# Two ScalarE steps placed elsewhere in a fused attention and routed expert kernel: base rows, keys' high part and one sign pass

## The chip, the cores and the metric

The kernel runs as one program on one core of a Trainium2 chip. The metric is device microseconds of that core; before the change three runs took 601.32 us (median), 597.29 and 603.12.

## The reference, cut to what matters

`x` is (8, 256, 512) and the context has the same shape. A layer norm without weights gives the queries; keys and values are the context itself. Attention runs over the channel axis, with 8 heads for each of 8 batch entries, that is 64 heads of 32 rows and 512 columns, and a logit factor from the integer `klen` of each batch entry.

```
s    = SCALE * log(klen)                          # one per batch entry
attn = softmax(s * einsum('bhdq,bhdk->bhqk', qh, kh))
x    = x + einsum('bhqk,bhdk->bhdq', attn, vh)
```

Behind it stands a second layer norm, whose result `y` goes through an expert layer with 64 experts of hidden size 128. The token chooses one expert from signs of the up weights (first the best of 8 clusters, then the best of its 8 experts), and only that expert counts:

```
hidden = relu((rmsnorm(y) * w) @ sign(up[e]).T * up_scale[e])
x      = x + y + (hidden @ sign(down[e]).T) * down_scale[e] * output_scale[e]
```

## The kernel before, in words

The kernel has two blocks. In each, every engine has its own program in an order written out by hand, and semaphores tie them together.

**Attention block.** The 2048 rows form 16 groups of 128 rows (4 heads of 32 rows each); a group is worked as two pairs of heads, p = 0 and p = 1. `body` runs four pairs, with the first and last passes unrolled around a loop. Queries and keys are split into a high and a low float16 part. GpSimd writes the two parts of the queries (`prep_q`, L949 to L962; the low part is L961). VectorE writes those of the keys into `parts[:, 2]` (`k_high`, L770 to L776) and `parts[:, 3]` (`k_low`, L778 to L784), two groups ahead, in the body of p = 1; the power of two that scales them comes from `k_powers`. SP then copies the parts into a stacked layout of 96 rows with six transfers of 128 KB (`load_stacks`, L497 for queries and L501 for keys). The stacks of group g + 1 are read by TensorE at the end of the body of (g, p = 0), in `scores_q` (L554).

TensorE makes scores twice: once with queries on the partitions (L554), for the row maxima that VectorE takes (L794) and turns into a row with `max_rows` (L574), and once with keys on the partitions (L588), for the exponentials of ScalarE (L676). `copy_rows` (L668) on ScalarE copies the row of maxima of the next pair into the stack, after which TensorE can make that pair's second scores. `values` (L609) multiplies the exponentials with the values, with ones beside them for the denominators. `evacuate` (L689) takes the result out.

SP runs one queue in order. After the six stack transfers it issues the next group's inputs (L487), the residual rows (L513), the values (L508), and the denominators of p = 1, 4 KB (L364, `collect_den`). VectorE inverts the denominators at the end of the body of p = 0 (`invert`, L403). SP writes them to HBM and reads them back spread over the partitions (L375, L379, `spread_inverses`), stores a finished group's norm (L386), collects the denominators of p = 0 (L364), and then issues the stacks two groups ahead (L497). GpSimd waits for the spread inverses, adds the residual (L428, L431), normalizes the finished group (`ln2`, `norm_y`) and prepares queries.

Beside this the expert weights' signs are taken. ScalarE loads 512 KB of up weights in each pair (`load_up`, L656) and takes their signs (L693). In the body of p = 1, between the third exponential and the fourth, it takes the signs of 512 KB of down weights (`signs_down`, L472), copies the row, and issues the load of the next down weights (`load_down`, L468).

**Expert block.** After the routing, tokens are gathered by expert into 32 tiles of 128 rows in blocks of 32, and `body_slots` runs four tiles a pass. Per tile t, TensorE turns the gathered rows (L1172) and multiplies with the expert's up signs (L1181) and, two tiles later, down signs (L1193). ScalarE writes the high part of the next tile's input (`split_high`, four instructions, L1277), the high part of the inner values (`hidden_high`, L1286) and the base row, which is the gathered row times a scale plus a bias per partition (`residual`, L1295), in the order split of t + 1, inner values of t, base row of t + 1. VectorE's order is the low part of t + 1 (`split_low`, L1475), the two steps of the inner values of t (L1485, L1490), the scaling of t - 2 and the sum with its base row (L1507, L1511), and the low part of the inner values of t (L1497). GpSimd gathers rows (L1547) and scatters results (L1556). In `residual` the wait is for results of an earlier tile and for the gather:

```
wait(act, gathered[tile.slot], 16 * tile.slot_turn + 16)
wait(act, res_ready, t - 3)
```

Of the kernel before, what the change touches and what calls it, by code (L numbers as in the profile page):

```python
# [28 lines left out]
ALU = mybir.AluOpType  # L29
ACT = mybir.ActivationFunctionType  # L30
# [4 lines left out]
B, C, L = 8, 256, 512  # L35
# [52 lines left out]
def build(nc, x, ctx_k, ctx_v, klen, up_h, dn_h, us_h, ds_h, os_h, w_h, ident_h, cst_h, out,  # L88
          inv_d, ytab, sctab):
    stack = ExitStack()  # L90
    with stack:
# [247 lines left out]
        def ok(g):  # L339
            return not isinstance(g, int) or 0 <= g < GROUPS  # L340
# [308 lines left out]
        @block.scalar  # L649
        def _(act):  # L650
            def load_up(n):

                if isinstance(n, int) and n >= NUP:
                    return
                wait(act, up_signed, n)
                act.dma_start(stage[:, 0], up_h[bass.ds(n, 1)].rearrange("a p n -> (a p) n"))\  # L656
                    .then_inc(w_in[0], 16)

            load_up(0)
            load_down(act, 0, 1)  # L660
            act.wait_ge(setup_dve, 1)
            act.activation(lnk[:, :], lnk[:, :], ACT.Ln).then_inc(lnk_ready, 1)

            def copy_rows(pr):
                if not pr.exists:
                    return
                wait(act, mrow_done, pr.n + 1)
                act.activation(qst[96:100, pr.par, pr.p],  # L668
                               mt_ps[96:100, :].unsqueeze(1).to_broadcast([4, 2, L]), ACT.Copy)\
                    .then_inc(mrow_copied, 1)  # L670

            def exps(pr, e, half):
                wait(act, st_done, pr.unit(e, half) + 1)
                wait(act, pv_done, 2 * pr.n - 1 + half)
                settle(act)
                act.activation(pt[:, 2 * half + e], st_ps[:, 2 * e:2 * e + 2, :], ACT.Exp,  # L676
                               scale=expscale[:, bass.ds(GH * pr.g + pr.j(e), 1)]).then_inc(exp_done, 1)

            def evacuate(pr):

                if not pr.exists:
                    return
                wait(act, pv_done, 2 * pr.n + 2)
                if pr.p == 0:
                    wait(act, y_done, pr.g - 1)
                else:
                    wait(act, dcol_in, 32 * pr.g)
                    wait(act, odd_moved, 32 * pr.g)
                act.activation((att[:, pr.par], odd)[pr.p], pv_ps[:, :], ACT.Copy).then_inc(att_evac, 1)  # L689

            def signs_up(n):
                wait(act, w_in[0], 16 * n + 16)
                act.activation(w_up[:, :, :, :].rearrange("p c e h -> p (c e h)")[:, bass.ds(n * CH, CH)],  # L693
                               stage[:, 0], ACT.Sign).then_inc(up_signed, 1)

            act.wait_ge(expscale_ready, 1)
            copy_rows(Pair(0, 0))

            def body(i):
                for k in range(4):  # L700
                    pr = Pair(i, k)
                    if pr.p == 0:
                        wait(act, expscale_ready, pr.g + 1)
                    exps(pr, 0, 0)
                    signs_up(pr.n)
                    exps(pr, 1, 0)
                    load_up(pr.n + 1)
                    evacuate(Pair(i, k - 1))
                    exps(pr, 0, 1)
                    if pr.p == 1:  # L710
                        wait(act, w_in[1], 16 * pr.g + 16)
                        signs_down(act, pr.g, 1)
                    copy_rows(Pair(i, k + 1))
                    if pr.p == 1 and ok(pr.g + 1):
                        load_down(act, pr.g + 1, 1)
                    exps(pr, 1, 1)

            bodies(act, body)
            evacuate(Pair(B - 1, 3))
            wait(act, up_signed, NUP)  # L720
            load_down(act, GROUPS, 0)
# [3 lines left out]
        def _(dve):  # L725
# [21 lines left out]
            def k_powers(g, b):  # L747

                if not ok(g):
# [16 lines left out]
                dve.tensor_scalar(kpow[:, 2:3].bitcast(I32), kpow[:, 1:2].bitcast(I32), -1.0,  # L766
                                  float(0x7F000000 + (12 << 23)), ALU.mult, ALU.add)\
                    .then_inc(kpow_step, 1)

            def k_high(g, par):  # L770
                if not ok(g):
                    return
                wait(dve, kpow_step, 4 * g + 4)
                wait(dve, stack_in, 96 * g)
                dve.tensor_scalar(parts[:, 2], kin[:, par, 0:L], kpow[:, 2:3], None, ALU.mult)\
                    .then_inc(khi_ready, 1)  # L776

            def k_low(g, par):  # L778
                if not ok(g):
# [54 lines left out]
            dve.wait_ge(head_of_ready, 1)  # L834
            dve.wait_ge(setup_dve, 2)
            k_powers(0, 0)
            k_high(0, 0)
            k_low(0, 0)
            x_sums(1, 1, 0)
            k_max(1, 1, 0)  # L840
            x_moments(1)
            k_powers(1, 0)
            k_high(1, 1)
            k_low(1, 1)
            n = [0]

# [20 lines left out]
            def body(i):  # L867
                for k in range(4):
# [3 lines left out]
                    reduce_scores(ahead, 1, 0)  # L872
                    if pr.p == 0:
                        stats2_sums(dve, pr.g - 2, pr.par)
                    else:
                        k_high(pr.g + 2, pr.par)
                    reduce_scores(ahead, 1, 1)
                    split_maxima(ahead)
                    if pr.p == 0:
# [356 lines left out]
        def _(act):  # L1236
# [62 lines left out]
            def body_slots(i):  # L1299
                for k in range(4):  # L1300
                    split_high(Tile(i, k + 1))
                    hidden_high(Tile(i, k))
                    residual(Tile(i, k + 1))

            act.wait_ge(clean, 2)
            split_high(Tile(0, 0))
# [318 lines left out]
```

## Time and profile before

| What | Value |
|---|---|
| median of three runs | 601.32 us (597.29 to 603.12) |
| the profiled execution, its own time | 601.16 us |
| its span, first to last instruction | 599.4 us |
| TensorE busy, matmul | 460.8 us (77%) |
| VectorE busy | 437.7 us (73%) |
| ScalarE busy | 326.4 us (54%) |
| GpSimd busy | 242.8 us (41%) |
| moved by DMA | 94.98 MB, mean 158 GB/s |

Busy times are unions of an engine's instructions over the span. Matmuls are pipelined and their ends are modelled, so a busy TensorE is not TensorE at its peak. An idle time in a row is that of the engine just before the instruction, with what ended it.

### The profile page before, as it was taken

What the parts mean: (1) busy time and instruction counts of PE and PEld (TensorE: products, weight loads), DVE (VectorE), ACT (ScalarE), POOL (GpSimd) and SP (SyncE); (2) the same over time, 40 slices, a digit from 0 to 9 for tenths busy, and PEclk for the clock granted to TensorE, in tenths of its full rate; (3) what the DMA queues carried; (4) which work ended last, traced back from release to release, by engine and by line L of the source; (5) the groups of instructions that cost most, each with busy time, mean ns of one, the idle gap of its engine ahead of it and who ended that gap; (6) DMA issues with size and microseconds to landing.
All of it is one profiled execution on the core that took longest, in us unless ns stands there. A gap on an engine that the chain in (4) does not pass through costs nothing. (4 is left out here: it accounts for less than half of the span.)

```text
span 599.4 us, 10752 instructions
## 1 busy us (share of the span) xinstructions
PE 460.8 (77%) x2327; PEld 205.9 (34%) x2328; DVE 437.7 (73%) x972; ACT 326.4 (54%) x469; POOL 242.8 (41%) x382
## 2 busy tenths in 40 slices
PE   1289788788798787888887878848845998989992
PEld 0023222223233222222222222238823555555550
DVE  4458587778678885897886885579773688888882
ACT  0048466666575765676666766724534455555540
POOL 8202215435435445355434542421313354555531
PEclk9999799889899997999998998976875799999997
DMA  4742872875965875966886783266765355443331
GB/s 147 144 118 76 198 209 76 210 153 183 211 148 181 216 168 159 217 159 187 218 174 171 183 190 118 99 202 177 253 203 168 91 170 170 154 150 104 88 69 27
DMA packets 56285, 94.98 MB, mean 158 GB/s; under 512 B 14112, under 2 KB 26720, under 8 KB 56260
## 3 DMA queue, kind: packets, MB, share of 16 engines
q1 hardware_dynamic: 41924, 52.70, 35.6%
q10 hardware_dynamic: 9216, 33.56, 19.2%
q0 software_dynamic: 5120, 8.44, 4.5%
q8 instruction: 9, 0.15, 0.1%
q14 instruction: 16, 0.13, 0.1%
HBM read 75.53 MB, written 12.87 MB: 147 GB/s over the span
## 5 line engine op out<-in xcount | busy, mean ns | idle before, releaser
L794 DVE TENSOR_REDUCE mx<-sq_ps 128x1 f32<-128x512 f32 x256 | 164.1, 683 | 73.0 <-PE sq_ps L554 72.1
L676 ACT ACTIVATE arena<-st_ps,expscale 128x1024 f32<-128x1024 f32 x128 | 140.2, 1112 | 30.7 <-PE st_ps L588 29.6
L609 PE MATMUL pv_ps<-arena 128*64 128x512 f32 x512 | 138.0, 663 | 1.1 <-ACT arena L676 1.0
L554 PE MATMUL sq_ps<-arena 96*128 96x512 f16 x256 | 92.2, 415 | 59.3 <-DMA arena<-arena 35.2
L588 PE MATMUL st_ps<-arena 100*128 100x512 f16 x256 | 82.1, 404 | 13.6 <-ACT arena L668 12.3
L668 ACT ACTIVATE arena<-mt_ps 4x1024 f16<-4x1024 f32 x32 | 32.5, 1017 | 100.2 <-PE mt_ps L574 100.2
L1193 PE MATMUL sq_ps<-w_dn,arena 128*128 x256 | 77.5, 390 | 1.5 <-DVE arena L1497 0.2
L609 PEld LDWEIGHTS pv_ps<-arena 128*64 128x64 f32 x512 | 46.9, 202 | 60.3 <-issue 56.8
L554 PEld LDWEIGHTS sq_ps<-arena 96*128 96x128 f16 x256 | 20.1, 98 | 135.2 <-DVE mx L794 68.2
L1475 DVE SCALAR_TENSOR_TENSOR arena<-st_ps,wn,arena 128x128 f16<-128x128 f32 x128 | 36.0, 344 | 27.4 <-ACT arena L1277 27.4
L1556 POOL DMA_INDIRECT out<-arena x32 | 32.4, 1012 | 56.3 <-DVE arena L1511 54.5
L428 POOL TENSOR_TENSOR arena<-arena 128x512 f32<-128x512 f32 x15 | 19.1, 1272 | 87.0 <-DMA arena<-inv_d 87.0
L1181 PEld LDWEIGHTS st_ps<-arena,w_up 128*128 x512 | 40.0, 99 | 32.0 <-issue 8.1
L1181 PE MATMUL st_ps<-arena,w_up 128*128 128x64 f16 x512 | 46.3, 199 | 3.1 <-DVE arena L1475 2.8
L1286 ACT ACTIVATE arena<-arena 128x128 f16<-128x128 f32 x32 | 9.9, 310 | 61.2 <-DVE arena L1490 57.4
L472 ACT ACTIVATE w_dn<-arena 128x1024 bf16<-128x1024 f32 (+1 forms) x32 | 33.7, 1052 | 16.2 <-DMA arena<-in_dn_h 16.2
L1547 POOL DMA_INDIRECT arena<-ytab,arena x32 | 33.0, 1032 | 20.7 <-ACT arena L1295 10.0
L816 DVE TENSOR_REDUCE sums_h<-w_up (+1 forms) x32 | 37.4, 1208 | 3.7 <-ACT w_up L693 3.7
L588 PEld LDWEIGHTS st_ps<-arena 100*128 100x128 f16 x256 | 22.4, 101 | 49.0 <-issue 20.7
L1277 ACT ACTIVATE arena<-st_ps,wn 128x128 f16<-128x128 f32 x128 | 35.9, 360 | 2.2 <-PE st_ps L1172 2.2
L693 ACT ACTIVATE w_up<-arena 128x1024 f32 (+1 forms) x32 | 33.6, 1051 | 0.0
L1172 PE MATMUL st_ps<-ident,arena 128*128 128x128 f32 x128 | 21.7, 297 | 12.9 <-DMA arena<-ytab,arena 5.8
(151 smaller groups left out, 591.2 us busy)
## 6 DMA issues: line engine op xcount, KB each, us to landing
arena<-in_up_h ACTq DMA_DIRECT2D x32, 512.0 KB, 3.4
arena<-in_dn_h ACTq DMA_DIRECT2D x32, 512.0 KB, 5.0
arena<-arena SPq DMA_DIRECT2D x96, 128.0 KB, 6.0
arena<-in_x SPq DMA_DIRECT2D x32, 256.0 KB, 7.2
arena<-sctab SPq DMA_DIRECT2D x128, 64.0 KB
ytab<-arena SPq DMA_DIRECT2D x16, 258.0 KB, 6.5
arena<-in_ctx_k SPq DMA_DIRECT2D x16, 256.0 KB, 8.6
arena<-in_ctx_v SPq DMA_DIRECT2D x16, 256.0 KB, 7.6
```

What stands on the lines that cost most here:

```text
L472: act.activation(w_dn[:, :, :].rearrange("p e n -> p (e n)")[:, bass.ds(m * CH, CH)], stage[:, s], ACT.Sign).then_inc(dn_signed, 1)
L554: pe.matmul(sq_ps[:, t, :], qst[0:96, pr.par, pr.p, e, q:q + P], kst[0:96, pr.par, pr.p, e, :], start=True, stop=True).then_inc(sq_done, 1)
L588: mm = pe.matmul(st_ps[:, 2 * e + c, :], kst[0:100, pr.par, pr.p, e, k:k + P], qst[0:100, pr.par, pr.p, e, :], start=True, stop=True)
L609: mm = pe.matmul(pv_ps[64 * e:64 * e + 64, :], values_and_ones(pr, e, 2 * half + c), pt[:, 2 * half + e, c, :], start=(half == 0 and c == ...
L676: act.activation(pt[:, 2 * half + e], st_ps[:, 2 * e:2 * e + 2, :], ACT.Exp, scale=expscale[:, bass.ds(GH * pr.g + pr.j(e), 1)]).then_inc( ...
L693: act.activation(w_up[:, :, :, :].rearrange("p c e h -> p (c e h)")[:, bass.ds(n * CH, CH)], stage[:, 0], ACT.Sign).then_inc(up_signed, 1)
L794: dve.tensor_reduce(mx[:, pr.slot, e, c:c + 1], sq_ps[:, t, :], AX.X, ALU.max, negate=True).then_inc(max_done, 1)
L816: dve.tensor_reduce(sums_h[:, bass.ds(8 * k, 8)], src[:, bass.ds(k * CH, CH)].rearrange("p (e h) -> p e h", h=HID), AX.X, ALU.add).then_in ...
L1181: mm = pe.matmul(h_ps[tile.par][:, b], w, xhl[:, tile.par, :, c, cols], start=(c == 0), stop=(c == KC - 1))
L1193: mm = pe.matmul(banks[tile.par], hz[:, tile.par, k, b * P:(b + 1) * P], w, start=(b == 0 and k == 0), stop=(b == TB - 1 and k == 1))
L1277: ins = act.activation(xhl[:, par, 0, c], st_ps[:, par, c * P:(c + 1) * P], ACT.Copy, scale=wn[:, c:c + 1])
L1475: ins = dve.scalar_tensor_tensor(xhl[:, par, 1, c], st_ps[:, par, c * P:(c + 1) * P], wn[:, c:c + 1], xhl[:, par, 0, c], ALU.mult, ALU.sub ...
```

## The change

Three calls move. `k_high` goes from VectorE to ScalarE, as an activation that copies with a scale per partition, with the same two waits; in the loop it stands in the body of p = 1, where the sign pass of the down weights stood. That sign pass and the load behind it go to the body of p = 0, so that the pass stands one pair earlier in each group. `residual` on ScalarE goes ahead of `hidden_high` in each tile.

```
+            def k_high(g, par):
+                if not ok(g):
+                    return
+                wait(act, kpow_step, 4 * g + 4)
+                wait(act, stack_in, 96 * g)
+                act.activation(parts[:, 2], kin[:, par, 0:L], ACT.Copy, scale=kpow[:, 2:3])\
+                    .then_inc(khi_ready, 1)
...
+            k_high(0, 0)
+            k_high(1, 1)
             act.wait_ge(expscale_ready, 1)
             copy_rows(Pair(0, 0))
...
                     exps(pr, 0, 1)
-                    if pr.p == 1:
+                    if pr.p == 0:
                         wait(act, w_in[1], 16 * pr.g + 16)
                         signs_down(act, pr.g, 1)
+                    else:
+                        k_high(pr.g + 2, pr.par)
                     copy_rows(Pair(i, k + 1))
-                    if pr.p == 1 and ok(pr.g + 1):
+                    if pr.p == 0 and ok(pr.g + 1):
                         load_down(act, pr.g + 1, 1)
                     exps(pr, 1, 1)
...
             k_powers(0, 0)
-            k_high(0, 0)
             k_low(0, 0)
...
             k_powers(1, 0)
-            k_high(1, 1)
             k_low(1, 1)
...
                         stats2_sums(dve, pr.g - 2, pr.par)
-                    else:
-                        k_high(pr.g + 2, pr.par)
                     reduce_scores(ahead, 1, 1)
...
                 for k in range(4):
                     split_high(Tile(i, k + 1))
+                    residual(Tile(i, k + 1))
                     hidden_high(Tile(i, k))
-                    residual(Tile(i, k + 1))
```

## Rows read from the trace of the kernel before

**Rows 1.** Busy time by stage: attention loop, expert stage; columns in the first line.

```profile
core 0: us, PE busy (x) PEld busy (x) DVE busy (x) ACT busy (x) POOL busy (x), PEclk, DMA share, GB/s
23.00:384.00 361.00, 294.78 (x1152) 98.17 (x1152) 276.04 (x559) 226.99 (x234) 144.54 (x265) 0.95 0.66 169
...
457.00:591.00 134.00, 118.71 (x896) 70.16 (x896) 104.73 (x288) 65.46 (x192) 60.51 (x60) 0.95 0.42 121
```

**Rows 2.** Waits, whole span: who, for whom, us in total, times, longest us.

```profile
ACT arena L1286 <- DVE arena L1490: 57.4, 30, 2.7
...
PE st_ps L1172 <- DVE arena L1475: 4.4, 6, 0.8
...
DVE arena L403 <- DMA arena<-arena: 3.8, 7, 0.7
...
PE st_ps L1181 <- DVE arena L1475: 2.8, 8, 1.0
```

**Rows 3.** Waits, 200 to 400 us.

```profile
PE sq_ps L554 <- DMA arena<-arena: 15.2, 8, 4.0
```

**Rows 4.** Order of time, SP's and ScalarE's queues: start us, us, instruction.

```profile
215.69 2.77 SPq L497 DMA_DIRECT2D arena<-arena  x3
215.78 0.35 ACTq L468 DMA_DIRECT2D arena<-in_dn_h  x1
...
239.31 1.94 SPq L497 DMA_DIRECT2D arena<-arena  x3
...
248.55 0.60 SPq L364 DMA_DIRECT2D arena<-arena  x1
...
261.64 0.64 SPq L497 DMA_DIRECT2D arena<-arena  x1
```

**Rows 5.** Busy time in two stretches of the attention loop, as rows 1.

```profile
215.69:229.50 13.81, 8.47 (x37) 2.77 (x35) 9.10 (x15) 8.78 (x9) 5.06 (x9) 0.99 0.98 229
...
229.50:239.31 9.81, 9.47 (x28) 3.30 (x30) 6.99 (x18) 5.24 (x6) 5.08 (x10) 0.67 0.28 94
```

**Rows 6.** DMA queues, ScalarE's: packets, MB, share of all transfer engines' time.

```profile
q10 hardware_dynamic: 9216, 33.56, 19.2%
```

**Rows 7.** Order of time, attention: start us, us, instruction, [idle before <-releaser].

```profile
229.50 1.03 PE L554 MATMUL sq_ps<-arena 96*128 96x512 f16 x2 [3.98 <-DMA arena<-arena]
...
255.94 0.25 DVE L403 RECIPROCAL arena<-arena 128x16 f32<-128x16 f32 x1 [0.64 <-DMA arena<-arena]
...
260.39 1.17 POOL L961 TENSOR_TENSOR arena<-arena 128x512 f16<-128x512 f32 x1
```

**Rows 8.** Groups of instructions: line, form, count | busy us, mean ns | idle before.

```profile
L1295 ACT ACTIVATE arena<-arena 128x512 f32<-128x512 f32 x32 | 25.6, 800 | 0.0
...
L689 ACT ACTIVATE arena<-pv_ps 128x512 f32<-128x512 f32 x32 | 19.2, 599 | 17.5 <-PE pv_ps L609 17.0 <-POOL arena L396 0.5
...
L775 DVE TENSOR_SCALAR arena<-arena,kpow 128x512 f16<-128x512 f32 x16 | 9.1, 570 | 7.2 <-DMA arena<-arena 7.1
```

**Rows 9.** Order of time, ScalarE and VectorE around the moved steps, as rows 7.

```profile
225.56 1.02 ACT L668 ACTIVATE arena<-mt_ps 4x1024 f16<-4x1024 f32 x1 [2.92 <-PE mt_ps L574]
...
238.74 1.05 ACT L472 ACTIVATE w_dn<-arena 128x1024 f32 x1
240.18 0.75 DVE L782 SCALAR_TENSOR_TENSOR arena<-arena,kpow 128x512 f16<-128x512 f32 x1
241.42 1.02 ACT L668 ACTIVATE arena<-mt_ps 4x1024 f16<-4x1024 f32 x1 [1.63 <-PE mt_ps L574]
```

**Rows 10.** Order of time, expert stage, one tile, as rows 7.

```profile
514.93 0.31 ACT L1286 ACTIVATE arena<-arena 128x128 f16<-128x128 f32 x1 [1.85 <-DVE arena L1490]
515.14 0.80 ACT L1295 ACTIVATE arena<-arena 128x512 f32<-128x512 f32 x1
515.85 1.12 ACT L1277 ACTIVATE arena<-st_ps,wn 128x128 f16<-128x128 f32 x4
517.00 1.13 DVE L1475 SCALAR_TENSOR_TENSOR arena<-st_ps,wn,arena 128x128 f16<-128x128 f32 x4 [0.58 <-ACT arena L1277]
...
518.28 0.58 PE L1181 MATMUL st_ps<-arena,w_up 128*128 128x64 f16 x4 [0.22 <-DVE arena L1475]
...
522.30 0.65 PE L1172 MATMUL st_ps<-ident,arena 128*128 128x128 f32 x4 [0.76 <-DVE arena L1475]
```

More of the change, by code:

```diff
@@ L677, in exps, with k_high @@
                                scale=expscale[:, bass.ds(GH * pr.g + pr.j(e), 1)]).then_inc(exp_done, 1)
+            def k_high(g, par):
+                if not ok(g):
+                    return
+                wait(act, kpow_step, 4 * g + 4)
+                wait(act, stack_in, 96 * g)
+                act.activation(parts[:, 2], kin[:, par, 0:L], ACT.Copy, scale=kpow[:, 2:3])\
+                    .then_inc(khi_ready, 1)
             def evacuate(pr):
@@ L694, in signs_up @@
                                stage[:, 0], ACT.Sign).then_inc(up_signed, 1)
+            k_high(0, 0)
+            k_high(1, 1)
             act.wait_ge(expscale_ready, 1)
@@ L709, in body @@
                     exps(pr, 0, 1)
-                    if pr.p == 1:
+                    if pr.p == 0:
                         wait(act, w_in[1], 16 * pr.g + 16)
                         signs_down(act, pr.g, 1)
+                    else:
+                        k_high(pr.g + 2, pr.par)
                     copy_rows(Pair(i, k + 1))
-                    if pr.p == 1 and ok(pr.g + 1):
+                    if pr.p == 0 and ok(pr.g + 1):
                         load_down(act, pr.g + 1, 1)
@@ L768, in k_powers @@
                     .then_inc(kpow_step, 1)
[L770 to L776, printed above, removed]
             def k_low(g, par):
@@ L836, in _ @@
             k_powers(0, 0)
-            k_high(0, 0)
             k_low(0, 0)
@@ L842, in _ @@
             k_powers(1, 0)
-            k_high(1, 1)
             k_low(1, 1)
@@ L874, in body @@
                         stats2_sums(dve, pr.g - 2, pr.par)
-                    else:
-                        k_high(pr.g + 2, pr.par)
                     reduce_scores(ahead, 1, 1)
@@ L1301, in body_slots @@
                     split_high(Tile(i, k + 1))
+                    residual(Tile(i, k + 1))
                     hidden_high(Tile(i, k))
-                    residual(Tile(i, k + 1))
             act.wait_ge(clean, 2)
```

## The prediction

> **What bounds the kernel now.** I first read the busy time by stage [rows 1]. Of the 599.4 us span the attention loop holds 361 us and the routed expert stage 134 us. In neither is one engine full (TensorE 82% and 89%, VectorE 76% and 78%, ScalarE 63% and 49%), so in both a chain that closes on itself must set the pace, and the next views were the waits and the order of time around them.
>
> In the attention loop the wait to see is TensorE's, for the stacked queries and keys of the next group: 15.2 us in 8 groups, 1.9 us each [rows 3]. The longest, 3.98 us, ends at 229.50 [rows 7], and the 9.8 us after it have a mean granted clock of 0.67, part at 1.2 GHz and part at 2.4 [rows 5]; what shorter waits give back in clock I leave out of the sum. The queue rows say why [rows 4]: the six stack transfers of a group start at 215.69, 239.31 and 261.64 us, so two groups take 45.95 us, 22.98 each. Within 0.1 us of the first start ScalarE's queue issues a 512 KB load of down weights. From the stacks' first issue until TensorE goes on at 229.5, the transfer engines are 0.98 busy; in the 9.8 us after it, 0.28 [rows 5]. So stacks and weights share a full resource while TensorE waits.
>
> Two other things end close to the stacks. The reciprocal of the denominators waits for a 4 KB transfer queued behind the large ones (0.64 us at 255.94 [rows 7]; 7 waits, 3.8 us in all [rows 2]), and SP's next steps hang on it. GpSimd's low part of the queries ends at 261.56, and the stacks go out at 261.64 [rows 7, 4]. Three chains are thus nearly equal; a gain on one is cut off by the next.
>
> In the expert stage the chain is ScalarE to VectorE and back, 3.89 us a tile [rows 10]: inner high part (514.93), base row (515.14, 0.80 us), the next tile's input split (515.85), its low part on VectorE (517.00 after 0.58 us idle), then the products and their sum, then the inner high part again, for which ScalarE has waited 1.85 us. All waits of that kind come to 57.4 us in 30 [rows 2]. The base row lies inside this circle, yet nothing in it needs it.
>
> **The change, part by part.**
>
> *Base row ahead of the inner high part.* ScalarE's path to the next input split loses 0.80 us, about 0.7 after the overlap of neighbours; the base row moves into the 1.85 us wait, which covers it with 1 us to spare. If that cover went, each of 32 tiles would pay up to 0.80. Its wait (results of four tiles before) is for work that VectorE does ahead of the sum for which the inner high part waits, so it holds nothing new. The row gather that the base row releases on GpSimd's queue comes after a scatter there and does not start sooner in steady state. But the circle is not alone: VectorE's own work is 3.3 us a tile (3.89 less the 0.58 idle), and TensorE has few real gaps. TensorE's waits on the low part are 2.8 us ahead of the up products and 4.4 us ahead of the transposes [rows 2]. Waits like the 0.76 us at 522.30 [rows 10] make up most of the 4.4; they stand at a pass's end, where TensorE's sequencer also loads registers and branches, so they remain. The 0.22 us of 518.28 can go. Upper end 2.8 + 4.4 = 7.2 us; lower end 0.22 in each of six looped passes, 1.3 us. I take 3.0, nearer the lower end, as the first pass and the last, without a branch, give a little more than 0.22.
>
> *The keys' high part on ScalarE.* VectorE loses 16 instructions of 570 ns, 9.1 us busy [rows 8]. On ScalarE nothing of this form stands; the nearest rows are a copy of 512 columns at 599 ns and the base row, which also takes its scale per partition, at 800 ns [rows 8]: I take 0.70, 11.2 us in all. It stands where the sign pass of 1.05 us stood (238.74 [rows 9]), after which ScalarE waited 1.63 us for TensorE's row maxima, so that pair gets 0.35 us more slack: nothing. VectorE's low part now waits for it. In that group ScalarE would be done at 238.74 + 0.70 = 239.44, and VectorE would come to the low part (240.18 now [rows 9]) some 0.4 sooner, at 239.8: cover 0.3 us. At 0.80 it is still 0.2. If it goes, the key stacks go out later by the excess, as do VectorE's next reductions: 16 x 0.1 to 0.2, 2 to 3 us. ScalarE's new wait for the powers and for the stacks before holds the row copy behind it, and with it TensorE's next scores; both have ended earlier in the pair. The two startup calls stand on ScalarE before anything that is ready sooner. VectorE's 0.4 us falls between two reductions whose inputs come from TensorE anyway: nothing.
>
> The Trainium skill (ScalarE: Activation LUTs, Rules for kernel authors) says to use VectorE, not ScalarE, for a multiplication. By that rule the move would cost 0.13 us a group, 2.1 in all, if ScalarE were on the path; the waits of 1.63 and 2.92 us around it [rows 9] say that it is not. The sum below would be 592.6 by the rule and is 590.5 by the rows.
>
> *The sign pass and its load, one pair earlier.* The pass falls into the 2.92 us that ScalarE waits at 225.56 [rows 9]: nothing, and 1.9 us of cover is left; without it 1.05 us in 16 groups. Its load moves too, and that decides. It leaves the stretch between the stacks' issue and their landing, and is issued behind the other row copy, near 225.7. Its price: ScalarE's queue takes 19.2% of all transfer engines' time for 64 such loads [rows 6], 0.192 x 599.4 / 64 = 1.80 us each. So the stacks can land up to 1.8 us sooner, and the bounds are a gain or a loss of 1.8 in each of 14 groups, 25 us. Of the two-group circle of 45.95 us the stacks' half has the load in it; the other half (inverse, residual, statistics, queries on GpSimd) does not. That is 1.8 per two groups, 0.9 a group. Part comes back: at 225.7 the queue ahead of the 4 KB transfer still has nearly 4 us of work, 2 without the load, and there the two share. I take 0.55 a group, 7.7 us over 14, between 0 and 0.9.
>
> **Sum.** The profiled execution took 601.16 us (span 599.4 and 1.8 around it), 0.16 under the median of 601.32: the sum holds for both. 601.2 - 3.0 - 7.7 = **590.5 us**. Its own range: expert stage 1.3 to 7.2, attention 3 to 12.6 (0.9 x 14), so 581 to 597.
>
> **Rivals.** *The reciprocal takes the wait (0.24).* If the moved load still goes ahead of the 4 KB transfer, this lands when it does now, VectorE stands at the reciprocal for what TensorE no longer waits, and the circle keeps its length. For it: the 0.64 us [rows 7] with 0.98 busy engines [rows 5]. Against: the engines' backlog ends soon after the new issue. Only the expert stage gains: 598.2. The Trainium skill (DMA: Bandwidth & Descriptors, Queues, rings and completion order) has the transfer engines serve the queues in turns by packets, and what SP and ScalarE issue share the same engines; the sharing agrees with 0.98, and by turns a load issued later than the 4 KB transfer can still overtake it, which leads to this rival's 598.2.
>
> *Stacks alone set the pace (0.13).* Then nearly all of the 1.9 us wait goes, at most 1.8 per group; as some waits are shorter than that, 1.4: 14 x 1.4 = 20 us, 601.2 - 3 - 20 = 578. For: the wait is TensorE's only long one. Against: GpSimd's end 0.08 us ahead of the stacks [rows 7, 4].
>
> *Slower (0.06).* The load in its new place delays the 4 KB transfer beyond what it does now. A net 1.0 us, some half of its 1.8, would be 14 us: 601.2 + 14 - 3 = 612. It decides from where the reciprocal's mean wait grows by more than the stacks' wait shrinks. Against it: the load's work is ahead of that transfer today as well, so at worst it stays there.
>
> That the change misses its aim in the expert stage (TensorE alone sets 3.89) is the lower end above.
>
> **Numbers.** Forecast 0.57, rivals 0.24, 0.13, 0.06. A measurement of this kernel tells 1%, 6.0 us, from no change. Faster than 595.3: 0.50 of the forecast's 0.57 (the part with more than 3 us from attention) and 0.13: 0.63. Within 1%: 0.07 and 0.24, 0.31. Slower 0.06. The range reaches over the first rival, and down to the second: 579 to 600.
>
> **What would show it.** Right: the base row directly behind the input split, tiles at 3.75 to 3.85 us, TensorE's 0.22 us gone; the stack wait under 1.2 us a group; the row copies' waits near 1.9 us in the sign pass's new pair; stack issues some 22.4 us apart. Wrong: the reciprocal waiting over 1 us per group with stack issues still 22.9 apart (first rival); VectorE waiting ahead of the keys' low part; tiles still 3.89 us; or GpSimd's low part now ending after SP is free, which would cap the gain below mine.

## The result and the profile after

The changed kernel takes **580.55 us** (median of four runs, 577.33 to 582.16) where the kernel before takes 599.34 (four runs beside it, 597.29 to 603.12): a ratio of 0.9705, interval 0.9653 to 0.9756. That is 18.8 us gained; the forecast was 10.7, to 590.5. The direction was right and the time lies in the range of 579 to 600, but it lies just under the forecast's own range, 581 to 597, and one term of the sum came out beyond the bounds that the prediction had set for it. Ratios and intervals, here and in the table of the experiments, are taken over fast runs alone (those within 1.5% of the fastest of the same kernel), so a few differ from the quotient of the two medians.

The profiled execution after took 582.16 us, its span 580.3; against the 601.16 of before that is 19.0 us. Taken apart by landmarks in both traces (start of the first scores, end of the last exponential of the attention loop, start of the first transpose of the expert stage, end of the last scatter's issue), the attention loop went from 366.9 to 359.5 us, the expert stage from 135.6 to 126.7, and the part between them from 66.7 to 64.2. The forecast had 7.7 for the first, 3.0 for the second, nothing for the third; it got 7.4, 8.8 and 2.5.

Busy time of the kernel after in the first stretch of [rows 1]:

```profile
core 0: us, PE busy (x) PEld busy (x) DVE busy (x) ACT busy (x) POOL busy (x), PEclk, DMA share, GB/s
23.00:384.00 361.00, 300.08 (x1180) 101.05 (x1180) 271.40 (x545) 241.36 (x255) 148.51 (x271) 0.95 0.66 170
```

TensorE gets further in the same 361 us (1180 matmuls for 1152). ScalarE is 14 us busier, most of it the keys' high part, and VectorE 5 us less busy.

Waits of the kernel after, whole span (who, for whom, us in total, times, longest us):

```profile
ACT arena L1286 <- DVE arena L1490: 41.3, 31, 2.7
...
PE sq_ps L554 <- DMA arena<-arena: 19.3, 7, 8.3
...
DVE stat L409 <- POOL arena L431: 11.5, 9, 2.6
...
PE mt_ps L574 <- DVE mhl L810: 9.1, 7, 2.1
...
DVE arena L786 <- ACT arena L684: 8.7, 2, 7.9
...
PE st_ps L1172 <- issue: 5.5, 9, 0.8
...
PE st_ps L1181 <- DVE arena L1475: 1.5, 1, 1.5
PE st_ps L1172 <- DVE arena L1475: 1.5, 5, 0.3
DVE arena L403 <- DMA arena<-arena: 0.5, 2, 0.3
```

The inner high part waits 16 us less than the 57.4 of [rows 2]. The reciprocal (L403) now waits 0.5 us in all, where it waited 3.8: the first rival wanted the opposite. The wait for the stacks (L554 for a transfer) holds 8.3 us of the startup; from 200 to 400 us it is this row, where [rows 3] had 15.2 us in 8:

```profile
PE sq_ps L554 <- DMA arena<-arena: 6.4, 4, 1.9
```

Two waits have grown: VectorE's statistics (L409) for GpSimd, 11.5 us where the trace before has 0.9, and TensorE's row maxima (L574) for VectorE, 9.1 where it has 1.8. Nothing in the prediction named them; what they cost the loop no run here shows.

The order of time of the kernel after, queues, around two groups (start us, us, instruction):

```profile
212.17 0.58 SPq L364 DMA_DIRECT2D arena<-arena  x1
212.94 1.95 SPq L497 DMA_DIRECT2D arena<-arena  x3
...
224.65 0.35 ACTq L468 DMA_DIRECT2D arena<-in_dn_h  x1
...
233.71 0.58 SPq L364 DMA_DIRECT2D arena<-arena  x1
...
235.61 1.94 SPq L497 DMA_DIRECT2D arena<-arena  x3
```

The load of down weights (L468) is out of the stretch behind the stacks' issue (L497), as in the plan: in [rows 4] the two stood 0.1 us apart, here 11.7. The stacks before these go out at 193.04 us, so two groups take 42.57 us instead of 45.95, 21.3 each; the forecast had 22.4. But neither pair of groups is typical: the 45.95 us, on which the prediction built its circle, are longer than the mean, and these are shorter. From group 5 to group 15 the mean step between stack issues is 22.20 us before and 21.85 after (21.6 in the second trace of the change). What moved clearly is the landing: the six transfers of a group have landed 12.3 us after the first issue before and 10.6 after, in both traces of the change (mean of groups 4 to 15). That is nearly the 1.80 us at which the prediction had priced the load.

Engines in the same stretch (start us, us, instruction, [idle before <-releaser]):

```profile
210.66 1.15 POOL L961 TENSOR_TENSOR arena<-arena 128x512 f16<-128x512 f32 x1
211.83 0.71 ACT L684 ACTIVATE arena<-arena,kpow 128x512 f16<-128x512 f32 x1
...
221.40 1.05 ACT L472 ACTIVATE w_dn<-arena 128x1024 f32 x1
...
224.52 1.02 ACT L668 ACTIVATE arena<-mt_ps 4x1024 f16<-4x1024 f32 x1 [2.08 <-PE mt_ps L574]
...
234.38 1.15 POOL L961 TENSOR_TENSOR arena<-arena 128x512 f16<-128x512 f32 x1
```

GpSimd's low part of the queries ends at 234.38 + 1.15 = 235.53, and the stacks go out 0.08 us later, while SP had been free since 233.71 + 0.58 = 234.29. In the group before it GpSimd ends at 211.81 and SP's own order decides (212.94). So the next chain already holds the stacks back in many groups, as the prediction's last sentence feared: the issue follows GpSimd's end by under 0.1 us in seven of the groups 5 to 15, where it did so in four before.

The order of time of the kernel after, expert stage, two tiles:

```profile
504.05 0.60 PE L1172 MATMUL st_ps<-ident,arena 128*128 128x128 f32 x4
504.49 0.28 PE L1181 MATMUL st_ps<-arena,w_up 128*128 128x64 f16 x4
...
504.62 0.31 ACT L1286 ACTIVATE arena<-arena 128x128 f16<-128x128 f32 x1 [1.47 <-DVE arena L1490]
504.80 0.60 PE L1193 MATMUL sq_ps<-w_dn,arena 128*128 x2
504.84 1.13 ACT L1277 ACTIVATE arena<-st_ps,wn 128x128 f16<-128x128 f32 x4
...
506.02 0.82 ACT L1295 ACTIVATE arena<-arena 128x512 f32<-128x512 f32 x1
506.04 1.12 DVE L1475 SCALAR_TENSOR_TENSOR arena<-st_ps,wn,arena 128x128 f16<-128x128 f32 x4
...
507.85 0.31 ACT L1286 ACTIVATE arena<-arena 128x128 f16<-128x128 f32 x1 [1.02 <-DVE arena L1490]
508.20 0.65 PE L1172 MATMUL st_ps<-ident,arena 128*128 128x128 f32 x4 [0.76 <-issue]
```

The input split (L1277) follows the inner high part (L1286) at once, the base row (L1295) lies in the wait behind it, and VectorE's low part (L1475) does not wait here. The inner high part comes back after 3.23 us here. The tiles of a pass are no longer equal: they take about 3.19, 3.65, 3.26 and 4.51 us, 14.6 in all, where four tiles of the kernel before took 15.64.

### The profile page after: what moved, and what is told of

It reads as the page before. It is cut to its first block and busy times, and to the rows that moved or that the text cites. A ratio compares the mean times of both kernels' runs of the same rounds, so it can differ in the third digit from the quotient of the medians.

```text
span 580.3 us, 10748 instructions
## 1 busy us (share of the span) xinstructions
PE 448.4 (77%) x2327; PEld 200.2 (34%) x2328; DVE 432.3 (74%) x956; ACT 338.8 (58%) x485; POOL 242.9 (42%) x382
## 5 line engine op out<-in xcount | busy, mean ns | idle before, releaser
L798 DVE TENSOR_REDUCE mx<-sq_ps 128x1 f32<-128x512 f32 x256 | 162.9, 684 | 62.8 <-PE sq_ps L554 62.1
L554 PE MATMUL sq_ps<-arena 96*128 96x512 f16 x256 | 90.7, 413 | 42.4 <-DVE mx L798 20.7
L588 PE MATMUL st_ps<-arena 100*128 100x512 f16 x256 | 83.3, 410 | 17.7 <-ACT arena L668 16.3
L554 PEld LDWEIGHTS sq_ps<-arena 96*128 96x128 f16 x256 | 20.2, 99 | 113.8 <-DVE mx L798 63.2
L1181 PEld LDWEIGHTS st_ps<-arena,w_up 128*128 x512 | 38.5, 100 | 26.5 <-issue 3.7
L1475 DVE SCALAR_TENSOR_TENSOR arena<-st_ps,wn,arena 128x128 f16<-128x128 f32 x128 | 36.0, 344 | 14.4 <-ACT arena L1277 13.4
L472 ACT ACTIVATE w_dn<-arena 128x1024 bf16<-128x1024 f32 (+1 forms) x32 | 33.7, 1052 | 18.0 <-DMA arena<-in_dn_h 17.9
L1181 PE MATMUL st_ps<-arena,w_up 128*128 128x64 f16 x512 | 42.2, 199 | 1.5 <-DVE arena L1475 1.5
L588 PEld LDWEIGHTS st_ps<-arena 100*128 100x128 f16 x256 | 21.6, 101 | 56.6 <-issue 26.8
L1277 ACT ACTIVATE arena<-st_ps,wn 128x128 f16<-128x128 f32 x128 | 36.3, 367 | 6.9 <-PE st_ps L1172 6.7
L1286 ACT ACTIVATE arena<-arena 128x128 f16<-128x128 f32 x32 | 9.9, 310 | 43.6 <-DVE arena L1490 41.3
```

Of the source, the lines that this page charges most:

```text
L472: act.activation(w_dn[:, :, :].rearrange("p e n -> p (e n)")[:, bass.ds(m * CH, CH)], stage[:, s], ACT.Sign).then_inc(dn_signed, 1)
L554: pe.matmul(sq_ps[:, t, :], qst[0:96, pr.par, pr.p, e, q:q + P], kst[0:96, pr.par, pr.p, e, :], start=True, stop=True).then_inc(sq_done, 1)
L588: mm = pe.matmul(st_ps[:, 2 * e + c, :], kst[0:100, pr.par, pr.p, e, k:k + P], qst[0:100, pr.par, pr.p, e, :], start=True, stop=True)
L798: dve.tensor_reduce(mx[:, pr.slot, e, c:c + 1], sq_ps[:, t, :], AX.X, ALU.max, negate=True).then_inc(max_done, 1)
L1181: mm = pe.matmul(h_ps[tile.par][:, b], w, xhl[:, tile.par, :, c, cols], start=(c == 0), stop=(c == KC - 1))
L1277: ins = act.activation(xhl[:, par, 0, c], st_ps[:, par, c * P:(c + 1) * P], ACT.Copy, scale=wn[:, c:c + 1])
```

## The experiments

The theory after the result: the change is two gains that do not meet. The base row's place gives some 8.8 us in the expert stage, because before it a closed circle of 3.89 us a tile through ScalarE and VectorE set the pace, and behind it TensorE's own order of a pass does; the load's place gives the rest in the attention loop. Rivals: that the gain is VectorE's relief (the keys' high part), that the sign pass's place matters, that the final sum on VectorE was the end of the circle, and that each wait costs in proportion.

Times are medians, with the kernel before run beside each set; a pass is four tiles of the expert stage, the stack waits are TensorE's gaps ahead of the first scores of groups 2 to 15, summed.

| Kernel | us (runs) | before (runs) | ratio, interval | pass, us | attention loop in the profile, us | stack waits, us |
|---|---|---|---|---|---|---|
| base row alone | 585.43 (4) | 600.25 (7) | 0.9758, 0.9689 to 0.9827 | 14.6 | 357.3 | 20.9 |
| the attention part alone | 591.35 (4) | 600.25 (7) | 0.9861, 0.9799 to 0.9923 | 15.6 | 361.5 | 13.1 |
| keys' high part alone | 595.63 (4) | 600.25 (7) | 0.9939, 0.9869 to 1.001 | 15.65 | 362.9 | 25.4 |
| sign pass and load | 588.36 (4) | 600.25 (7) | 0.9805, 0.9746 to 0.9865 | 15.6 | 355.8 | 14.4 |
| load alone | 586.25 (4) | 598.91 (29) | 0.9862, 0.9747 to 0.9977 | 15.6 | 353.2 | 13.4 |
| sign pass alone | 597.57 (10) | 598.91 (29) | 1.0063, 1.0005 to 1.0121 | 15.6 | 368.0 | 26.4 |
| short sum | 598.05 (12) | 598.91 (29) | 0.9956, 0.9869 to 1.0042 | 15.6 | 369.0 | 27.5 |
| base row, short sum | 590.31 (10) | 598.91 (29) | 0.99, 0.9856 to 0.9945 | 14.6 | 366.4 | 25.1 |
| half the row ahead | 596.92 (1) | 599.65 (11) | | 15.1 | 369.3 | 26.4 |
| base row and load | 582.36 (6) | 599.65 (11) | 0.9739, 0.9686 to 0.9792 | 14.6 | 356.4 | 14.9 |
| base row, pass and load | 581.12 (6) | 599.65 (11) | 0.9717, 0.9663 to 0.9771 | 14.6 | 358.7 | 13.1 |
| the change again | 579.40 (6) | 599.65 (11) | 0.9671, 0.962 to 0.9722 | 14.6 | 359.5 | 11.1 |

One reading of this table governs the others. Five of these traces have the attention loop exactly as before (before itself, base row, short sum, both, half the row), and it took 366.9, 357.3, 369.0, 366.4 and 369.3 us in them: the same code spreads over 12 us. The pass of the expert stage, from the fourth on, has one value per order of the program, to within 0.15 us. So of the expert stage one profile says enough; of the attention loop only medians and the summed waits do.

**Base row alone.**

```
                 for k in range(4):
                     split_high(Tile(i, k + 1))
+                    residual(Tile(i, k + 1))
                     hidden_high(Tile(i, k))
-                    residual(Tile(i, k + 1))
```

> The kernel before with the base row ahead of the inner high part, and nothing else of the change. Theory A (the expert stage was mis-sized, as the two profiles say): 8 to 10 us faster, a pass of four tiles 14.6 us in place of 15.7, attention unchanged. Theory B (the price of 3.0 us holds for the base row alone, and the rest of what the expert stage gained came with the attention part, for instance by the state in which the stage is entered): 2 to 4 us faster.

The pass fell from 15.64 to 14.6 us and the expert stage to 126.9, all of what the whole change gets there. The median is 14.8 us under before, more than those 8.7 and more than the 8 to 10 of theory A; the other 6 lie in an attention loop that was not touched, and in the kernel with the short sum, which has the same loop, they are not there (8.6 us under before at the medians, 6.0 by the ratio). I take them for spread; that they are is not shown, since the base row alone was timed in one set only.

**The attention part alone**: the change with the two lines above left as they were (the edit is against the changed kernel).

```
                     split_high(Tile(i, k + 1))
-                    residual(Tile(i, k + 1))
                     hidden_high(Tile(i, k))
+                    residual(Tile(i, k + 1))
```

> The kernel before with both attention parts of the change (keys' high part on ScalarE, sign pass and load of down weights in the other pair) and the expert stage as before. Theory A: 7 to 11 us faster (7.7 in the attention loop, 0 to 3 in the token scores behind it, where the granted clock may fall differently). Theory B: 15 to 17 us faster.

8.9 us under before, passes of before (15.6), stack waits halved (13.1 for 26.5). With the 8.8 us that the trace shows for the expert stage that is 17.7, of the 18.8 measured, so the two gains are separate as far as these runs can tell.

**Keys' high part alone**, on ScalarE, ahead of the sign pass that stays in p = 1.

```
+            k_high(0, 0)
+            k_high(1, 1)
             act.wait_ge(expscale_ready, 1)
...
                     if pr.p == 1:
+                        k_high(pr.g + 2, pr.par)
                         wait(act, w_in[1], 16 * pr.g + 16)
                         signs_down(act, pr.g, 1)
...
-                    else:
-                        k_high(pr.g + 2, pr.par)
                     reduce_scores(ahead, 1, 1)
```

> The kernel before with the keys' high part alone on ScalarE, in the body of p = 1 ahead of the sign pass, which stays there with its load. If the load's place is what pays in attention, as forecast: 0 to 2 us faster, stack waits as before (1.9 us a group). If it is the keys' high part (VectorE's 9 us, or the key stacks earlier): 6 us or more faster. If the sign pass behind it now delays the row copy: up to 3 us slower.

4.6 us under before at the medians, more than the 0 to 2 expected and less than the 6 of its rival; the interval takes in no change, and the stack waits stay (25.4). VectorE's relief by 9 us of work is not what the change gained.

**Sign pass and load**, with the keys' high part on VectorE.

```
-                    if pr.p == 1:
+                    if pr.p == 0:
                         wait(act, w_in[1], 16 * pr.g + 16)
                         signs_down(act, pr.g, 1)
                     copy_rows(Pair(i, k + 1))
-                    if pr.p == 1 and ok(pr.g + 1):
+                    if pr.p == 0 and ok(pr.g + 1):
                         load_down(act, pr.g + 1, 1)
```

> The kernel before with the sign pass and its load in the body of p = 0, keys' high part on VectorE, expert stage as before. If the load's place is what pays: 6 to 10 us faster, stack waits under 1.2 us a group, stacks landing some 11 us after their first issue in place of 12.3. If the keys' high part pays: 0 to 2 us faster.

11.9 us under before, above the 6 to 10 expected and at least what the whole attention part gets. The keys' high part adds nothing that can be seen to it.

**Load alone and sign pass alone.** The load goes to p = 0 of its own group and the pass stays; or the pass goes and the load stays.

```
(load alone)
-                    if pr.p == 1 and ok(pr.g + 1):
-                        load_down(act, pr.g + 1, 1)
+                    if pr.p == 0 and (not isinstance(pr.g, int) or pr.g > 0):
+                        load_down(act, pr.g, 1)
(sign pass alone)
-                    if pr.p == 1:
+                    if pr.p == 0:
                         wait(act, w_in[1], 16 * pr.g + 16)
                         signs_down(act, pr.g, 1)
```

> The kernel before with the load of the down weights alone issued elsewhere: in the body of p = 0 of its own group, one pair ahead of its sign pass, which stays in p = 1. If the load's place is what pays in attention: 6 to 10 us faster, stacks landing some 11 us after their first issue, as when pass and load move together (11.9 us faster, measured). If the sign pass's place pays: 0 to 2 us.

> The kernel before with the sign pass alone in the body of p = 0; the load stays in the body of p = 1, behind the row copy, at the time of the stacks' issue. If the load's place pays: 0 to 2 us faster and stack waits as before (1.9 us a group). If the pass's place pays: 6 to 10 us faster.

The load alone gains 12.7 us at the medians and 8.2 by the ratio, with an interval from 1.4 to 15; the pass alone gains 1.3 at the medians and loses some 4 by the ratio, so nothing, or a little less than nothing. The order of time with the load alone:

```profile
208.78 1.95 SPq L497 DMA_DIRECT2D arena<-arena  x3
218.16 0.35 ACTq L468 DMA_DIRECT2D arena<-in_dn_h  x1
...
228.73 1.05 ACT L472 ACTIVATE w_dn<-arena 128x1024 f32 x1
229.62 1.94 SPq L497 DMA_DIRECT2D arena<-arena  x3
```

and with the pass alone:

```profile
214.31 1.95 SPq L497 DMA_DIRECT2D arena<-arena  x3
216.10 0.34 ACTq L468 DMA_DIRECT2D arena<-in_dn_h  x1
225.57 1.06 ACT L472 ACTIVATE w_dn<-arena 128x1024 f32 x1 [2.61 <-DMA arena<-in_dn_h]
```

In the first, 9.4 us lie between the stacks' issue and the load, and the next stacks follow after 20.84 us. In the second the load stands 1.8 us behind the stacks, as it does before the change in other groups, and the sign pass (L472), now with only one pair between load and use, waits 2.61 us for it. So **the load's place is the gain, and the pass need not move for it**: in the first of these kernels the pass stays where it was. The stacks say the same in all traces: with the load in its new place the six transfers land 10.4 to 10.7 us after the first issue (seven traces, mean of groups 4 to 15), with the load in its old place 11.9 to 12.7 (seven traces).

**Short sum**, on the kernel before and on base row alone. The last sum of a tile on VectorE (the base row added to the result) is cut from 512 columns to 32, so that the output lacks most of the base row.

```
-                dve.tensor_tensor(res[:, tile.slot], res[:, tile.slot], base[:, tile.slot], ALU.add)\
-                    .then_inc(res_ready, 1)
+                dve.tensor_tensor(res[:, tile.slot, 0:32], res[:, tile.slot, 0:32],
+                                  base[:, tile.slot, 0:32], ALU.add).then_inc(res_ready, 1)
```

> The kernel before with the sum of a tile's product and base row cut to 32 of 512 columns (the rest of the output is left without base row), so VectorE does some 0.45 us less per tile. If the circle between ScalarE and VectorE sets the pace, in which that sum lies beside ScalarE's steps: pass 15.6 us as before and total within 1 us of before. If VectorE's own work set it: passes of 13.9 us, 13 us faster. As the attention program is that of before, this also shows how far an unchanged attention loop spreads.

> The kernel with the base row alone ahead (14.8 us faster, measured, of which its expert stage shows 8.7), and the same cut sum. If TensorE is the end of the gain: pass 14.6 us as with the base row alone. If VectorE (3.3 us of work a tile) is: 14.0 us or less. In total 13 to 16 us faster if the excess over 8.7 belongs to this expert stage's order, 8 to 11 if it was chance in the attention loop.

The instruction did become short; in the groups of the second kernel it is

```profile
L1511 DVE TENSOR_TENSOR arena<-arena 128x32 f32<-128x32 f32 x32 | 6.2, 192 | 1.1
```

192 ns for 692. Neither pass moved: 15.63 for 15.64, and 14.6 for 14.6. Half a microsecond a tile of VectorE's work is worth nothing in either order, so VectorE's 3.3 us of work a tile, which the prediction named, sets the pace neither before nor after. That TensorE's own order of a pass sets it after is argued from this, from its 26.83 us of busy time in 29.22 (below) and from the circle, which is 3.2 us without a wait for TensorE; no run gives TensorE less to do.

**Half the row ahead.** The base row in two halves of 256 columns, the first ahead of the inner high part, the second behind it.

```
                     split_high(Tile(i, k + 1))
+                    residual(Tile(i, k + 1), 0)
                     hidden_high(Tile(i, k))
-                    residual(Tile(i, k + 1))
+                    residual(Tile(i, k + 1), 1)
```

> The base row is computed in two halves of 256 columns, the first ahead of the inner high part and the second behind it, so that about 0.4 us of it leaves the circle through ScalarE and VectorE instead of 0.8. Everything else is as before the change. Theory one (the circle of 3.89 us set the pace before, and TensorE's own work with its own pass end sets 14.6 us per pass of four tiles after): the circle falls to about 3.89 - 0.45 = 3.45 to 3.55 us, under TensorE's 3.65, so a pass falls to 14.6 to 14.8 us, and 515 -> 508 us of the expert stage's 135.5 becomes 127 to 128. Rival (every wait of TensorE costs in proportion, through the lead its sequencer loses): half the row taken out gives half the gain, a pass of 15.0 to 15.3 us and an expert stage of 131 to 132.

The pass came out at 15.1, in the rival's interval and not in the theory's; the expert stage, 130.4 us, lies just under the rival's 131. The order of time shows what was wrong with the expectation (the circle's instructions on ScalarE; lines stand a little lower in this file):

```profile
528.73 0.31 ACT L1286 ACTIVATE arena<-arena 128x128 f16<-128x128 f32 x1 [1.44 <-DVE arena L1496]
528.95 0.58 ACT L1297 ACTIVATE arena<-arena 128x256 f32<-128x256 f32 x1
...
532.41 0.31 ACT L1286 ACTIVATE arena<-arena 128x128 f16<-128x128 f32 x1 [1.36 <-DVE arena L1496]
532.62 0.58 ACT L1297 ACTIVATE arena<-arena 128x256 f32<-128x256 f32 x1
```

Half the columns take 0.58 us and not 0.40, so only 0.22 of the 0.80 us left the circle, and it is 532.41 - 528.73 = 3.68 us, 3.89 less 0.21: **the circle follows its content to the hundredth**, as the theory says and a proportional loss does not. It is 3.89 us in three of four tiles of the kernel before, too (3.97 in the fourth). Here three tiles of a pass take 3.67 to 3.75 us. The fourth, at the pass's end, takes 3.97 to 4.04: TensorE comes late out of its loop turn there, as it does in the kernel after (4.51). Four circles of 3.67 and some 0.4 more, nearly all of it at the end, are the 15.1. Seen from TensorE, from one tile's first transpose to the next, the four tiles of a pass take 4.84, 3.44, 3.89 and 3.48 us before, 4.61, 3.44, 3.59 and 3.41 with half the row ahead, and 4.15, 3.44, 3.59 and 3.41 with the whole row. So the first 0.21 us of each tile bring about half of the 1.04 us a pass: all that there is in the later tiles, and part of the first, which reaches over the pass's end. The rest of the 0.80 brings the other half, 0.46, in that first tile alone: neither the sharp floor of the theory nor the rival's proportion.

**Three combinations**: base row and load; base row, pass and load (the change with the keys' high part left on VectorE); and the change itself. Their diffs are unions of those above.

> Two of the change's four parts and no more: the base row ahead of the inner high part, and the load of down weights one pair earlier; the sign pass stays in the second pair and the keys' high part on VectorE. If the base row's place gives 8.7 us in the expert stage and the load's place gives the attention loop all that the change gives there (12 us at mean in the load-alone run), this takes 599 - 8.7 - 11 = 578 to 580 us, the same as the changed kernel within 1%. If the sign pass's place or the keys' high part on ScalarE is needed for the gain once both others are there, it is over 585 us. Expert passes 14.6 us, stack waits 12 to 15 us, reciprocal waits 1 to 2 us.

> The change without its keys' high part on ScalarE: base row, sign pass and load are moved, the keys' high part stays on VectorE. If that part is worth nothing (the prediction's term), the time is the changed kernel's, 578 to 582 us. If it costs, as the 3 us between the two earlier runs with and without it would have it, this is 575 to 578 us. If it gives something by freeing 9 us of VectorE's busy time, this is 583 to 587 us.

> The changed kernel itself, on the same chip as the two combinations, so that they are compared with it and not only with the kernel before: 577 to 584 us, an expert pass of 14.6 us. Its attention stage in the profile may lie anywhere between 352 and 366 us, since the loop of the unchanged kernel itself spread over 357 to 369.

582.36, 581.12 and 579.40, each with runs that span 4 to 5 us. The first lies between the 578 to 580 expected and the 585 from which the other moves would be needed; the other two are where they were expected. Two of the four moves, base row and load, reach within 3 us of the change, and no combination beats it. Whether the keys' high part on ScalarE gives the last 1.7 us stays open: here the kernel with it is 1.7 ahead, in the earlier set (591.35 with it, 588.36 without) 3.0 behind. The two waits that grew are larger with it: 10.6 to 11.5 us (L409) and 8.5 to 9.1 (L574) in the three traces that have the load moved and the keys' high part on ScalarE, 6.1 to 8.0 and 4.7 to 6.1 in the four that leave it on VectorE.

## Why the prediction was right or wrong

**The expert stage: the term that was mis-sized.** The prediction took 3.0 us, between 1.3 and 7.2, and 8.8 came, more than its upper end; this is the step that failed. It saw the circle, its 3.89 us and the 0.8 that would leave it, and then priced the gain by TensorE's visible gaps: 0.22 us inside the pass, while the 0.76 at its end would remain. In a sense both were read rightly. The 0.22 is gone (504.49 above starts without a wait), and a gap of 0.76 still stands at a pass's end (508.20). What failed is that **the gaps were taken for all that waiting costs TensorE**. Two passes of both kernels, from one turn to the same turn two passes on, before:

```profile
522.30:553.58 31.28, 28.34 (x224) 16.93 (x225) 25.99 (x73) 16.34 (x48) 16.34 (x17) 1.00 0.40 128
```

and after:

```profile
508.20:537.42 29.22, 26.83 (x224) 16.31 (x224) 26.07 (x73) 17.26 (x48) 16.38 (x17) 1.00 0.43 135
```

The same 224 matmuls at the same granted clock, 1.00, are 28.34 us busy before and 26.83 after. Of the 2.06 us gained, 1.51 are TensorE's busy time and only 0.55 its idle time (2.94 to 2.39). The groups of TensorE in these stretches say which; before, and then after:

```profile
L1181 PE MATMUL st_ps<-arena,w_up 128*128 128x64 f16 x128 | 11.1, 195 | 0.4 <-DVE arena L1475 0.4
L1172 PE MATMUL st_ps<-ident,arena 128*128 128x128 f32 x32 | 5.0, 278 | 2.1 <-DVE arena L1475 1.5 <-issue 0.6
```

```profile
L1181 PE MATMUL st_ps<-arena,w_up 128*128 128x64 f16 x128 | 10.0, 194 | 0.0
L1172 PE MATMUL st_ps<-ident,arena 128*128 128x128 f32 x32 | 5.0, 277 | 2.1 <-issue 1.5 <-DVE arena L1475 0.6
```

The up products (L1181) have the same count and the same length of one, 195 ns, yet 1.1 us less busy time: before, they lie further apart. The transposes keep their 2.1 us of idle time, which only changed its name, from VectorE to issue: that is the gap of which the prediction said that it remains. One stretch of the kernel before makes it plain (TensorE, around the row of 518.28 in [rows 10]):

```profile
517.47 0.60 PE L1172 MATMUL st_ps<-ident,arena 128*128 128x128 f32 x4
...
518.91 0.60 PE L1193 MATMUL sq_ps<-w_dn,arena 128*128 x2
519.35 0.28 PE L1181 MATMUL st_ps<-arena,w_up 128*128 128x64 f16 x4
```

Behind its wait of 0.22 us the group of four up products takes 0.58 us: with 0.20 each, their starts lie (0.58 - 0.20) / 3 = 0.13 apart. After the change the group at 504.49 takes 0.28, starts 0.03 apart. From the transposes to the down products it is 518.91 - 517.47 = 1.44 us before and 504.80 - 504.05 = 0.75 after: **a gap of 0.22 us stood for 0.69**. Another tile of the pass loses 0.30 more with no gap at all (its turn to the next takes 3.89 before and 3.59 after). Those two are 0.99 of the 1.04 us of a settled pass. The first passes gain less (0.56 and 0.89); the seven steps from pass to pass give 6.3 of the 8.8 us, and the stretch from the last pass's start to the last scatter 2.5. That the starts spread because TensorE's sequencer must load each product's expert number behind the wait, which it otherwise does ahead of it, fits the program (each product's weights are addressed by a register) and the trace: before, the sequencer's three register instructions of 46 ns stand at 518.32, 518.44 and 518.56, between the four starts (518.28 to 518.66); after, they stand at 504.21, 504.33 and 504.46, ahead of the first start at 504.49. No run here tests it alone.

The figure for it stood in [rows 10]: the group of 518.28 lasts 0.58 us where the next group behind it (519.35) takes 0.28. By an estimate from these, with 0.30 added for each of the two groups of a pass that the circle of 3.2 us (3.89 less 0.7) no longer holds up, the gap of 0.22 becomes 0.82 a pass, 6.6 us over eight passes instead of 3.0; that is still 2.2 short of what came. The sign "tiles at 3.75 to 3.85" missed too: 3.65 at mean, 3.19 to 4.51 each.

**The attention loop.** 7.7 was forecast, for the load's move; the profiled pair has 7.4. The medians say more: the load alone gained 12.7 (8.2 by the ratio), the sign pass with it 11.9, the whole part 8.9, and the kernels with the base row moved as well 8.5 to 11.5 over the 8.8 of the expert stage. The fourteen traces taken together say about the forecast: the loop takes 365.7 us at mean in the seven with the load in its old place (357.3 to 369.3) and 357.8 in the seven with it moved (353.2 to 361.5), 7.9 less, and the mean step between stack issues from group 5 to group 15 falls from 22.3 to 21.7 us, 0.6 for the 0.55 forecast. The mechanism held, step by step: the load is the gain (load alone, pass alone), the stack wait fell to 11.1 us over 14 groups, 0.8 each, under the 1.2 given as a sign; the row copies wait 2.08 us in the sign pass's new pair ([rows 9] had 2.92, the prediction 1.9). The size was right or somewhat low, but one reason given for it was not: the 0.9 us a group that the two-group circle allows was cut to 0.55 for what the moved load would take from the 4 KB transfer, and the reciprocal's wait fell instead, from 3.8 us to 0.5 in one trace of the change and 1.2 in the other. That the step came out near 0.55 all the same is luck in that part.

**The terms at nothing.** The keys' high part took 714 ns on ScalarE, between the two bounds and next to the 0.70 taken:

```profile
L684 ACT ACTIVATE arena<-arena,kpow 128x512 f16<-128x512 f32 x16 | 11.4, 714 | 12.6 <-DMA arena<-arena 11.2 <-DVE kpow L778 1.4
```

VectorE's low part waits for it twice, at startup alone, so the cover of 0.3 us held in the loop. Its price there lies within the spread, as the kernels with and without it show in both directions. By the rule on multiplications of the Trainium skill (ScalarE: Activation LUTs, Rules for kernel authors) it would cost 2.1 us; 714 ns against the 570 of [rows 8] agrees with its direction for one instruction, and the two sets, 3.0 us against it and 1.7 us for it, show no price for the kernel. The sign pass in itself is worth nothing, as said.

**The rivals.** "The reciprocal takes the wait" is refuted by 0.5 and 1.2 us where it needed more than 14, and by the shorter step between stack issues. Its sentence on queues that the transfer engines serve in turns (the Trainium skill, DMA: Bandwidth & Descriptors, Queues, rings and completion order) led to 598.2; that time did not come, and no run here shows in which order those packets went. "Stacks alone set the pace" forecast 578, near the 580.55, for another reason: it wanted 20 us from the attention loop and 3 from the expert stage, and the loop gave 7 to 13; 0.8 us a group of the wait is still there, and GpSimd's end is 0.08 us ahead of the stacks in many groups. Nothing went the way of "slower".

**What stays open.** The part between the two stages took 2.5 us less in the profiled pair. It lies anywhere between 62.8 and 67.4 us in the traces of all kernels here, none of which touches it, so it is not counted for the change. And 1 to 3 us of the attention loop, the keys' high part among them, can't be told from its spread with these runs.

## What to carry to other kernels

When a chain through other engines closes on itself, do not price its shortening by the idle gaps of the engine that waits in it: look also at how far apart its instructions start behind each gap, and count that as waiting, since it stands in the profile as busy time. When a transfer is moved, look at what is issued within a few microseconds of it on the other queue; here one 512 KB load out of the way of the stacks was worth about as much as the other gain, the base row's place. And before two profiles of a loop are compared, find out how far the unchanged loop spreads.

## What was unexpected of the hardware

- A TensorE wait of 0.22 us, ahead of four products whose weights are addressed by registers, went with a loss of 0.69 us: the four starts behind it lay 0.13 us apart instead of 0.03, with register instructions of TensorE's sequencer between them. Over the stage the up products' busy time went from 46.3 to 42.2 us with 512 instructions of 199 ns in both.
- On ScalarE half the columns of the base row (256 of 512) take 0.58 us and the whole 0.80, so a step halved lost only 0.22 us.
- The attention loop, with the same instructions, took 357.3 to 369.3 us in five profiles, while the passes of the expert stage, from the fourth on, repeat to within 0.15 us.
